# A state-space kernel generated on 128 partitions, and a convolution stage with its evictions on ScalarE

### What is the reference?

```python
x = x + s4(layernorm(x))                 # the part that changes
x = x + ffn(layernorm(x))                # x*in_scale @ sign(W).T * out_scale + bias, routed scales
x = x + attention(layernorm(x))
x = x + ffn(layernorm(x))

def s4(u):                               # u: 4096 long sequences
    Omega = exp(-2j*pi*arange(L)/L);  g = 2/step*(1-Omega)/(1+Omega);  c = 2/(1+Omega)
    denom = g[:, None] - Lambda[None, :]                     # 4096 x 64, complex
    cauchy = lambda v: (v[None, :] / denom).sum(-1)
    k00, k01, k10, k11 = cauchy(conj(Ct)*B), cauchy(conj(Ct)*p), cauchy(conj(q)*B), cauchy(conj(q)*p)
    K = ifft(c * (k00 - k01 / (1 + k11) * k10)).real         # the convolution's kernel
    return causal_convolution(u, K) + D*u
```

### What was edited?

The generation works on 128 partitions (64 states times two halves of the frequencies) in four blocks of 512 with a buffer set each, so that the loads are all issued at the start and no block waits for the buffers of another; ScalarE forms the squares and denominators, VectorE the reciprocal, GpSimd one of the two products. The Cauchy terms become the stationary operand, so that the sums come out with frequencies on partitions, and the trip through HBM before the inverse transform goes away; the transform is split 128 x 32. `ttoep` is loaded directly from the padded taps: the normalised input is written with each block of 128 reversed instead, which replaces the eight reversing matmuls and their copies. In the convolution stage ScalarE evicts all four batches of each transpose; VectorE makes the input's statistics two tiles ahead, at the end of a tile; and TensorE starts a group as soon as the batches that it reads are evicted, with the transposes shifted by one group.

```diff
+    e.dma_start(out=g.col[:, 2:3], in_=bass.AP(g.ls_in, 0, [[0, 128], [1, 1]])).then_inc(g.k_sc, 16)
+    e.dma_start(out=g.kv[:, 0:9], in_=g.s4v.ap()).then_inc(g.k_sc, 16)
+    e.dma_start(out=g.vct[:], in_=g.vcT.ap()).then_inc(g.k_sc, 16)
+    e.dma_start(out=g.kmask[:], in_=g.cn["kmask"].ap()).then_inc(g.k_sc, 16)
+    for k in range(4):
+        e.dma_start(out=g.kdre[k][:], in_=g.cn["om_re"].ap()[:, k * 512:(k + 1) * 512]).then_inc(g.k_om[k], 16)
+        e.dma_start(out=g.kdim[k][:], in_=g.cn["om_im"].ap()[:, k * 512:(k + 1) * 512]).then_inc(g.k_om[k], 16)
+    load_x(0)
+    e.dma_start(out=g.kconst[:], in_=g.cn["kconst"].ap()).then_inc(g.k_kc, 16)
+    e.dma_start(out=g.col[:, 1:2], in_=bass.AP(g.d_in, 0, [[0, 128], [1, 1]])).then_inc(g.k_kc, 16)
+    e.dma_start(out=g.ident_sb[:], in_=g.cn["ident_bf"].ap()).then_inc(g.k_kc, 16)
+    e.dma_start(out=g.ones_sb[:], in_=g.cn["ones_bf"].ap()).then_inc(g.k_kc, 16)
+    e.wait_ge(g.k_v, 1)
     e.dma_start(out=bass.AP(g.kpad, 0, [[127, 1], [1, 127]]), in_=g.zrow[0:1, 0:127]).then_inc(g.k_pad, 16)
-    e.wait_ge(g.k_act, 6)
-    e.dma_start(out=bass.AP(g.kpad, 127, [[64, 64], [1, 64]]), in_=g.kmat_bf[:]).then_inc(g.k_pad, 16)
+    load_x(1)
+    load_x(2)
+    load_bias(0)
+    e.wait_ge(g.k_kmat, 1)
+    e.dma_start(out=bass.AP(g.kpad, 127, [[128, 32], [1, 128]]), in_=g.kmat[:]).then_inc(g.k_pad, 16)
     e.wait_ge(g.k_pad, 32)
-    e.dma_start(out=g.hank.ap()[:, 0:D].rearrange("q (d f) -> q d f", d=CH),
+    e.dma_start(out=g.ttoep.ap().rearrange("q (d f) -> q d f", d=CH),
                 in_=bass.AP(g.kpad, 0, [[1, 128], [128, CH], [1, 128]])).then_inc(g.k_hank, 16)
...
+    for k in range(4):
+        e.wait_ge(g.k_om[k], 32)
+        e.activation(g.ksq[k][:], g.kdre[k][:], AF.Square, bias=g.kv[:, 9:10], scale=g.col[:, 3:4]).then_inc(g.k_sq, 1)
+        e.activation(g.ksi[k][:], g.kdim[k][:], AF.Square, bias=g.kv[:, 10:11], scale=g.col[:, 3:4]).then_inc(g.k_sq, 1)
+        e.wait_ge(g.k_sq, 2 * k + 2)
+        e.activation(g.kdre[k][:], g.kdre[k][:], AF.Identity, bias=g.kv[:, 9:10], scale=g.col[:, 3:4]).then_inc(g.k_den, 1)
+        e.activation(g.kdim[k][:], g.kdim[k][:], AF.Identity, bias=g.kv[:, 10:11], scale=g.col[:, 3:4]).then_inc(g.k_den, 1)
+    e.wait_ge(g.k_pe, 6)
+    e.copy(g.kmat[:], PB[2][0:32, 0:128]).then_inc(g.k_kmat, 1)
...
+    def norm_half(i, o, src, v, h):
+        if v:
+            e.wait_ge(g.s_tp, 4 * (v - 1) + 2 * h + 2)
+        cols = slice(h * 2048, (h + 1) * 2048)
+        e.activation(reversed_blocks(g, h), g.xb[xbuf(i)].ap()[:, cols].rearrange("p (a b) -> p a b", a=16), AF.Identity,
+                     bias=src[:, o + 4:o + 5], scale=src[:, o + 3:o + 4]).then_inc(g.s_ln, 1)
+
     ln1(0)
-    for b in (1, 3):
+    for b in range(4):
         evict_t(0, b, g.lnT[0])
     for i in range(NI):
+        v1 = ln1_event(i + 1)
         if i >= 1:
             ln2(i - 1)
             if i - 1 >= 14:
                 e.wait_ge(g.s_rs[2], 128 * 5)
-            for b in (1, 3):
+            for b in (0, 1):
                 evict_t(ln2_event(i - 1), b, g.act[i - 1])
         if i < 15:
-            ln1(i + 1)
+            o = 8 * ((i + 1) % 2)
+            rstd(g.s_var1, i + 2, o, g.col1, (g.s_rd, i + 2))
+            norm_half(i + 1, o, g.col1, v1, 0)
+        if i >= 1:
+            for b in (2, 3):
+                evict_t(ln2_event(i - 1), b, g.act[i - 1])
+        if i < 15:
+            norm_half(i + 1, o, g.col1, v1, 1)
         if i >= 1:
             route_exp(i - 1)
-            route_copy(i - 1, i - 1)
         if i < 15:
             if i >= 1:
                 e.wait_ge(g.s_cv, 8 * i)
-            for b in (1, 3):
-                evict_t(ln1_event(i + 1), b, g.lnT[(i + 1) % 2])
+            for b in (0, 1):
+                evict_t(v1, b, g.lnT[(i + 1) % 2])
+        if i >= 1:
+            route_copy(i - 1, i - 1)
+        if i < 15:
+            for b in (2, 3):
+                evict_t(v1, b, g.lnT[(i + 1) % 2])
     ln2(15)
...
+    for k in range(4):
+        e.wait_ge(g.k_sq, 2 * k + 2)
+        step(e.tensor_add(g.ksq[k][:], g.ksq[k][:], g.ksi[k][:]))
+        e.wait_ge(g.k_den, 2 * k + 2)
+        e.reciprocal(g.ksq[k][:], g.ksq[k][:]).then_inc(g.k_rec, 1)
+        e.wait_ge(g.k_rec, k + 1)
+        e.tensor_mul(g.kdre[k][:], g.kdre[k][:], g.ksq[k][:]).then_inc(g.k_ivr, 1)
...
+    step(e.tensor_scalar(K(3), K(3), 1.0, None, ALU.add))
+    step(e.tensor_mul(TP(0), KP(3), KP(3)))
+    step(e.tensor_add(T(2), T(0), T(1)))
+    step(e.reciprocal(T(2), T(2)))
...
     x_stats(0, 0, 8)
-    for b in (0, 2):
-        evict_t(0, b, g.lnT[0])
     x_stats(1, 0, 8)
     for i in range(NI):
         for og in range(NOG):
             conv_epilogue(i, og)
-            if og in (2, 3) and 1 <= i < 15:
-                x_stats(i + 1, 4 * (og - 2), 4 * (og - 1))
-            if i >= 1:
-                z = g.act[i - 1]
-                if og == 3:
-                    if i - 1 >= 14:
-                        e.wait_ge(g.s_rs[2], 128 * 5)
-                    evict_t(ln2_event(i - 1), 0, z)
-                if og == 4:
-                    evict_t(ln2_event(i - 1), 2, z)
-                if og == 5:
-                    route_max(i - 1)
-            if og == 6 and i < 15:
-                if i >= 1:
-                    e.wait_ge(g.s_cv, 8 * i)
-                for b in (0, 2):
-                    evict_t(ln1_event(i + 1), b, g.lnT[(i + 1) % 2])
+            if og == 7:
+                aggregate(i, 8 * i, g.s_b1, n_b1.n, g.s_var2)
+            if og == 6 and i >= 1:
+                route_max(i - 1)
             if og >= 4 and i >= 2:
                 for gi in (2 * og - 8, 2 * og - 7):
                     in_scale(i - 2, g.act[i - 2], gi, in_bank(i - 2, gi))
-            if og == 5 and i >= 1:
+            if og == 6 and i >= 1:
                 route_norm(i - 1)
-        aggregate(i, 8 * i, g.s_b1, n_b1.n, g.s_var2)
+            if og >= 6 and i + 2 < NI:
+                x_stats(i + 2, 4 * (og - 6), 4 * (og - 5))
...
-    e.matmul(PB[6][0:64, 0:64], K("E2_imn"), K("Z_im"), start=False, stop=True).then_inc(g.k_pe, 1)
-    e.wait_ge(g.k_hank, 16)
-    for i in range(8):
-        if i >= 2:
-            e.wait_ge(g.k_toep, i - 1)
-        e.matmul(PB[4 + i % 2][:], g.prev_sb[:], g.hank[:, i * 512:(i + 1) * 512],
-                 start=True, stop=True).then_inc(g.k_pe, 1)
-    e.wait_ge(g.k_toep, 8)
-    e.wait_ge(g.k_act, 6)
+    e.wait_ge(g.k_sc, 64)
+    for k in range(2):
+        e.matmul(PB[k][:, 0:1], g.vct[:, 128 * k:128 * k + 128], g.kv[0:64, 8:9], start=True, stop=True).then_inc(g.k_pe, 1)
+    e.wait_ge(g.k_v, 2)
+    for k in range(4):
+        e.wait_ge(g.k_ivr, k + 1)
+        e.wait_ge(g.k_ivi, k + 1)
+        for u in range(4):
+            q = 4 * k + u
+            cols = slice(128 * u, 128 * u + 128)
+            e.matmul(PB[2][:, 16 * q:16 * q + 16], g.kdre[k][:, cols], g.kva[:], start=True, stop=False)
+            mm = e.matmul(PB[2][:, 16 * q:16 * q + 16], g.kdim[k][:, cols], g.kvb[:], start=False, stop=True)
+    mm.then_inc(g.k_pe, 1)
+    e.wait_ge(g.k_at, 1)
+    e.matmul(PB[3][0:32, 0:256], g.kt[:, 448:480], g.kconst[:, KC_E1:KC_E1 + 256], start=True, stop=False).then_inc(g.k_pe, 1)
...
     transposes_x(0, range(4))
+    e.wait_ge(g.k_hank, 16)
+    e.wait_ge(g.k_kmat, 1)
     for i in range(NI):
-        evicted(ln1_event(i))
         for og in range(NOG):
             n = 8 * i + og
+            if og % 2 == 0:
+                e.wait_ge(g.s_te[(og // 2) % 2], 2 * ln1_event(i) + og // 4 + 1)
             if n >= 3:
                 e.wait_ge(g.s_ce, n - 2)
             bank = PB[CONVB[n % 3]]
@@ -1233,16 +1189,18 @@
             mm.then_inc(g.s_cv, 1)
             if i >= 1:
                 v = ln2_event(i - 1)
-                if og == 3:
+                if og == 4:
                     transposes_x(v, (0, 1))
-                if og == 4:
+                if og == 5:
                     transposes_x(v, (2, 3))
-                if og == 5:
+                if og == 6:
                     logits(i - 1, v, g.act[i - 1])
-                if og == 6:
+                if og == 7:
                     route_t(i - 1)
             if og == 6 and i < 15:
-                transposes_x(ln1_event(i + 1), range(4))
+                transposes_x(ln1_event(i + 1), (0, 1))
+            if og == 7 and i < 15:
+                transposes_x(ln1_event(i + 1), (2, 3))
             if og >= 4 and i >= 2:
                 in_scales(i - 2, i - 2, (2 * og - 8, 2 * og - 7))
```

More of the change, by code:

```diff
@@ L35 @@
 CORD = (7, 6, 0, 1, 2, 3, 4, 5)
[L37 to L40, removed]
+KC_W = 900
+KC_C, KC_E1, KC_E2, KC_TW, KC_F = 0, 64, 320, 576, 832
 def _host_consts():
@@ L48, in _host_consts @@
     cc = (np.complex64(2.0) / (1 + Om)).astype(np.complex64)
[L50 to L53, removed]
+    i128, i32 = np.arange(128), np.arange(32)
+    E1 = np.exp(2j * np.pi * np.outer(i128, i128) / 128.0)
+    Tw = np.exp(2j * np.pi * np.outer(i32, i128) / 4096.0)
```

(186 more changed lines are left out.)

101 lines of the change are left out of this document (4 added, 97 removed).

### Where does the old version spend its time?

One profiled execution on the slowest core, in us unless ns is written; L12 is line 12 of the kernel. 1 busy time (PEld: TensorE's weight loads), 2 busy tenths in 40 slices (PEclk: granted clock), 3 DMA queues, 4 the chain that ended last, 5 costly groups with the idle time before them and its releaser, 6 DMA issues.

```text
span 4627.8 us, 57765 instructions; the slowest of 8 cores (4600.6 to 4627.8 us)
## 1 busy us (share of the span) xinstructions
PE 4122.1 (89%) x21180; PEld 1899.9 (41%) x21180; DVE 1771.7 (38%) x2791; ACT 879.3 (19%) x1074; POOL 167.3 (4%) x321
## 2 busy tenths in 40 slices
PE   2388888879999999979999999999868979999999
PEld 0044444434444444434444444434334434444444
DVE  3455655543333333550022223354454532222232
ACT  0122222231221211440000000000005431111110
POOL 0000000000000000000000000000000000000000
PEclk9998888888999999989999999999988989999999
DMA  2022232241444444774444445767756453444442
GB/s 75 16 89 75 83 94 78 76 91 42 105 111 112 112 112 112 220 222 78 75 76 73 76 75 98 156 167 155 173 158 184 147 133 90 114 113 113 114 107 79
DMA packets 216698, 506.87 MB, mean 110 GB/s; under 512 B 25031, under 2 KB 25160, under 8 KB 214248
## 3 DMA queue, kind: packets, MB, share of 16 engines
q1 hardware_dynamic: 172120, 343.51, 23.5%
q0 software_dynamic: 44304, 159.67, 21.0%
HBM read 528.37 MB, written 134.36 MB: 143 GB/s over the span
## 4 chain that ended last, share of the span: by engine, by line
PE 77%; DVE 10%; DMA 7%; issue 4%; ACT 1%; SPq 1%; DVEq 0%; ACTq 0%; POOLq 0%
PE PB L1269 35%; PE PB L1328 17%; PE PB L1416 9%; PE PB L1231 8%; DMA rch<-r_scr 4%; PE PB L1181 2%; PE PB L1213 2%; DVE st L907 1%; DVE xb L936 1%; PE PB L1257 1%; PE PB L1432 1%; DMA rq<-r_scr 1%; DVE xb L939 1%; DMA ring<-wffn_pk 1%; DVE PB L1002 1%
## 5 line engine op out<-in xcount | busy, mean ns | idle before, releaser
L1269 PE MATMUL PB<-ring,act 128*128 128x512 bf16 x8192 | 1836.3, 385 | 37.4 <-ACT osc L686 36.3
L1269 PEld LDWEIGHTS PB<-ring,act 128*128 128x128 bf16 x8192 | 796.7, 99 | 1019.3 <-issue 110.0
L1328 PE MATMUL PB<-act,wa 128*128 128x512 bf16 x3584 | 781.8, 380 | 3.4 <-DVE act L1014 3.4
L1231 PE MATMUL PB<-ttoep,lnT 128*128 128x512 bf16 (+3 forms) x2304 | 538.7, 397 | 13.2 <-DVE xb L936 11.9
L1328 PEld LDWEIGHTS PB<-act,wa 128*128 128x128 bf16 x3584 | 351.2, 98 | 427.8 <-issue 7.3
L1002 DVE TENSOR_TENSOR PB<-PB,osc 128x512 f32<-128x512 f32 x256 | 179.2, 700 | 772.3 <-PE PB L1269 724.3
L1416 PE MATMUL PB<-ring,act 128*128 128x512 bf16 x2048 | 455.1, 382 | 6.4 <-DVE rch L1091 6.3
L686 ACT CAST osc<-PB 128x512 bf16<-128x512 f32 x256 | 132.4, 597 | 1259.1 <-PE PB L1257 1259.0
L1231 PEld LDWEIGHTS PB<-ttoep,lnT 128*128 128x128 bf16 x2304 | 234.3, 105 | 310.2 <-issue 109.9
L1181 PE MATMUL PB<-ident_sb,lnb 128*128 128x128 bf16 x2048 | 165.4, 238 | 162.8 <-DVE act L923 92.2
L1416 PEld LDWEIGHTS PB<-ring,act 128*128 128x128 bf16 x2048 | 198.2, 98 | 242.5 <-issue 13.8
(11 more groups left out here) (160 smaller groups left out, 1814.8 us busy)
## 6 DMA issues: line engine op xcount, KB each, us to landing
rch<-r_scr SPq DMA_DIRECT2D x384, 256.0 KB, 3.7
ring<-wffn_pk POOLq DMA_DIRECT2D x128, 512.0 KB, 8.6
r_scr<-rch SPq DMA_DIRECT2D x256, 256.0 KB, 2.6
rq<-r_scr SPq DMA_DIRECT2D x128, 512.0 KB, 4.5
wa<-wqkv_pk POOLq DMA_DIRECT2D x112, 512.0 KB, 5.3
xb<-x_in SPq DMA_DIRECT2D x16, 2048.0 KB, 11.2
r_scr<-xb SPq DMA_DIRECT2D x128, 256.0 KB, 2.0
ring<-wproj_pk POOLq DMA_DIRECT2D x64, 512.0 KB, 9.3
```

The lines of the kernel that those rows point to most:

```text
L1231: mm = e.matmul(bank[:, poff:poff + w], g.lnT[i % 2][:, J * 128:(J + 1) * 128], g.ttoep[:, roff:roff + w], start=(J == 0), stop=(J == 4 * ...
L1269: mm = e.matmul(PB[b][:], z[:, c * 128:(c + 1) * 128], g.ring[k][:, cc * 512:(cc + 1) * 512], start=(c == 0), stop=(c == CH - 1))
L1328: mm = e.matmul(PB[(2 * h + hp) % 6][:], g.wa[k][:, cc * 128:(cc + 1) * 128], mov, start=(c == 0), stop=(c == CH - 1))
```

### How long did it take before?

| what | value |
|---|---|
| time, median of 3 (lowest) | 4615.01 us (4612.53) |
| profiled execution: its time, span in the profile | 4629.3 us, 4627.8 us |
| TensorE busy over the span | 4122.1 us, 89% |
| VectorE, ScalarE busy | 1771.7 us (38%), 879.3 us (19%) |
| first convolution matmul of the stage starts (chain of waits) | 227.10 us |
| last convolution matmuls end (chain of waits) | 1006.7 us |
| granted clock of TensorE over 1400 to 2000 us (FFN) | 1.00 |

### Faster or slower?

Change in run time: -7.0%.

The kernel now takes 0.930 of the time of before, 95% interval 0.921 to 0.939: its undisturbed executions took 4302.0 to 4308.0 us, those of the kernel before 4612.5 to 4661.1 us with a median of 4615.01 us. (Some executions are disturbed on one die; only the others are compared.) The profiled execution took 4307.37 us, with a span of 4305.6 us.

The account below looks back on a forecast made before the run. It held that the generation and convolution stage lie on the path that sets the end, TensorE's work following in order; 157 us plus 85 us made 242, 4615 - 242 = 4373 us, 8 times in 10 between 4325 and 4430.

Parts of the forecast that it names:

- The generation: Serial chain before the first convolution: convolution expected to start at about 70 us instead of 227 us, 157 us saved.
- the reciprocal: In the generation on VectorE: half as many columns on 128 partitions, so 3.3 us instead of 6.56 us.
- the first tile's statistics and transposes: Last part of the start before the first convolution: counted as "a few more" us in the about 70 us.
- a block: In the generation on VectorE: a block with its sum and product some 4.7 us, four blocks 19 us.
- storing the taps and reading the Toeplitz tile: At the end of the generation, before the first convolution: counted with 9 us.
- The waits for evictions: Convolution stage: TensorE's waits for VectorE's evictions, 76.9 + 31.6 us, about 7 us a tile, go as ScalarE takes the evictions.
- new waits: Convolution stage: about 2 us a tile set against the gain, on VectorE's statistics at the tile's end and the epilogue behind them.
- The clock: Convolution stage: granted clock falls to 0.50 after a wait, mean 0.82; fewer waits should return some, within net 5.5 us a tile.

### Why was the prediction wrong, and where it was right?

**The outcome.** The change took the kernel from 4615 us to about 4305 us. The traces put 161.7 us on the generation, 152.8 us on the convolution stage and 7.7 us on what follows; that is some 12 us more than the times differ, since the profiled execution of the kernel before took 4629.3 us. The prediction was 4373 us, with 4325 to 4430 us as the range: right in direction and mechanism, its gain too small by some 70 us, all of it in the stage.

**The generation: right.** 157 us were predicted and 161.7 measured. Half as many columns halved the reciprocal (6.56 to 3.36 us), and the waits between the rounds are gone: blocks follow one another every 5.99 us. The terms named in the prediction's sum add up to 58 of its 70 us, which leaves 12 for the first tile's statistics and transposes; these took 13.8 us (from 51.6 to 65.4 us). That the total came within 5 us is in part luck, since errors cancelled: a block took 5.99 us rather than the 4.7 predicted, with 1.06 us of it in a sum that was slower while GpSimd's product ran, so four blocks cost some 5 us more; and storing the taps and reading the Toeplitz tile, counted with 9 us, ran beside the first tile's statistics. With the new generation and the old stage the kernel took 4469.5 us, 157 us less than the kernel before measured beside it (about 4626 us), and its stage was 779.6 us, as before.

**The waits for evictions: right.** The prediction took away about 7 us a tile of waiting on VectorE and put 2 us of new waits back. The traces show 108.5 us less on evictions. The waits on VectorE's epilogue rose from 11.9 to 44.8 us, 2.1 us a tile. TensorE's idle time fell by 75.5 us, 4.7 a tile against the 5 predicted.

**The clock: mis-sized, and this is the step that failed.** The prediction said that fewer waits should return "some clock", and priced it at half a microsecond a tile (5.5 net, of which 5 were waits; it made 85 us of that for the stage, where 16 tiles give 88). It was worth 77.3 us, 4.8 us a tile, as much as the waits. The kernel before shows what a wait costs behind its end. Windows of one of its tiles (stretch, its us, busy us of TensorE, weight loads, VectorE, ScalarE and GpSimd with instructions, granted clock, DMA share, GB/s):

```profile
372.00:374.00 2.00, 0.00 (x0) 0.00 (x0) 1.80 (x4) 0.00 (x0) 0.00 (x0) 0.98 0.27 101
374.00:377.00 3.00, 0.00 (x0) 0.00 (x0) 2.79 (x6) 0.00 (x0) 0.00 (x0) 0.50 0.77 167
377.00:379.00 2.00, 1.73 (x16) 1.63 (x16) 1.79 (x4) 0.00 (x0) 0.00 (x0) 0.50 1.13 270
379.00:382.00 3.00, 3.00 (x15) 1.50 (x14) 2.04 (x4) 2.44 (x5) 0.00 (x0) 0.50 0.86 328
382.00:384.00 2.00, 2.00 (x6) 0.76 (x5) 0.00 (x0) 2.00 (x2) 0.00 (x0) 0.50 0.52 199
384.00:387.00 3.00, 3.00 (x19) 1.40 (x17) 0.00 (x0) 1.34 (x1) 0.00 (x0) 0.97 0.01 4
```

TensorE waits from 372 to 377 us; the granted clock falls to 0.50, the level of 1.2 GHz, and stays there until 384 us. The 6.7 us of work from 377 to 384 us run at half the clock, so some 3.4 us of them are lost (an estimate): part of the wait is paid again behind its end. The second wait of a tile, 2.1 us, had the same behind it (0.54 and then 0.50 in the following 5.6 us). That the clock is the cause, and not the order or the shape of the work, was shown by filling the waits of the kernel before with useless matmuls: the mean clock of the stage rose from 0.85 to 1.00 and the kernel became 2% faster, 4521.8 us, with 462 matmuls more to do. The Trainium skill, "TensorE: Matmul & The Clock Gate", section "Loop structure matters more than you think", says that the loop nest decides whether matmuls stay warm, and gives a long wait between matmuls as the bad case (in its example for a DMA, here for a copy); these traces agree, with 0.85 over the stage with the waits and 1.00 with the waits filled.

The prediction had both numbers, 0.50 behind a wait and 0.82 over 97 us of the stage before (over the whole stage it was 0.85). The share that could come back was legible from them: with levels of 1.00 and 0.50 a mean of 0.82 is some 35 of the 97 us at 0.50, waits among them, so that up to 17 us of work were lost in two tiles (an estimate), where the prediction gave back 1 us.

**Main cause of the stage's gain.** The evictions left VectorE's queue, where they stood behind the next tile's statistics. VectorE's timeline in the kernel before, ahead of the end of that same wait (start us, us, engine, line, operation):

```profile
368.88 2.46 DVE L907 BATCH_NORM_STATS2 st<-xb 128x6 f32<-128x512 f32 x4
371.25 0.73 DVE L936 SCALAR_TENSOR_TENSOR xb<-xb,col,PB 128x512 f32<-128x512 f32 x1
372.09 0.49 DVE L939 TENSOR_SCALAR xb<-xb,col 128x512 f32<-128x512 f32 x1
372.68 0.69 DVE L941 BATCH_NORM_STATS2 st<-xb 128x6 f32<-128x512 f32 x1
373.29 2.45 DVE L907 BATCH_NORM_STATS2 st<-xb 128x6 f32<-128x512 f32 x4
375.85 0.37 DVE L913 BATCH_NORM_AGGREGATE col<-st 128x2 f32<-128x48 f32 x1
376.33 0.15 DVE L914 TENSOR_SCALAR col<-col 128x1 f32<-128x1 f32 x1
376.43 0.69 DVE L923 COPY act<-PB 128x1024 bf16<-128x1024 bf16 x1
```

The copy takes 0.69 us and waits behind 4.9 us of statistics, for which TensorE is not waiting. With the new generation and ScalarE's evictions alone, in the old order, the kernel took about 4310 us and the stage 611.7 us instead of 779.6: 167.9 us, more than the whole change made of it. ScalarE's copy is slower, 1.01 us, but TensorE never waited more than 0.8 us for one in the stage (1.3 us for the first). The copy's speed is therefore not what counts, and the place in the queue would explain it: in the kernel after, with half of the evictions back on VectorE but the statistics out of their way, the stage took only 10.4 us more. That kernel also has the later transposes, which give a copy more time; moving the statistics alone, with VectorE evicting in the old order, was not tried, so the queue's share by itself is argued and not shown.

**Given back.** The statistics at a tile's end stand ahead of the next tile's first epilogue, so TensorE waits up to 3.6 us there, and the stage's mean clock is 0.97 and not 1.00. With the statistics put back in the middle of the tile the kernel took 4260.2 us, some 45 us less, and that wait was 0.4 us in all. The prediction saw this wait at its size, 2 us a tile, without the clock behind it.
